# Routed experts of layer 0: 256-token tiles, weights split into fp16 parts and held stationary

### What is the reference?

```python
def body(acc, params):                      # once per expert, all in float32
    w1w, w1b, w2w, w2b, wgw, wgb, g = params
    y = gelu(einsum('bsd,fd->bsf', x, wgw) + wgb, approximate=False)   # D = 128, F = 512
    h = y * (einsum('bsd,fd->bsf', x, w1w) + w1b)
    out = einsum('bsf,df->bsd', h, w2w) + w2b
    return (acc + out * g[..., None], None)  # g is zero but for the token's two experts
```

### What was edited?

Tiles hold 256 tokens, and there are 40 of them (32 + 8) instead of 72. At the end of the attention of layer 0, ScalarE and VectorE split the loaded float32 weights, in 24 parts of 512 columns, into a high and a low fp16 half, in place. In `experts0` the products with the up weights hold 128x128 of weights stationary while 256 tokens move, three fp16 passes for one float32 product, so that hidden features come out on partitions: biases are then a column per partition (given to the activation, and to VectorE's multiply), and the four transposes of the hidden features are gone. The activations are split in two fp16 parts as well. The down product keeps tokens stationary, with 128 weight columns moving, in three fp16 passes. `tables` writes 256 zero rows behind each region, in 16 scatters instead of 8.

```diff
+def weight_part(g, k):
+    halves = g.w0[:, k, :].bitcast(F16)
+    return g.w0[:, SHIFT + k, :], halves[:, 0:SPLIT_PART], halves[:, SPLIT_PART:2 * SPLIT_PART]
...
-NT = 2 * NB + E0
+NT = NB + E0
...
 # attention of layer 0, end of VectorE's part (N_SPLIT = 24, SHIFT = 2)
+            for k in range(N_SPLIT):
+                full, high, low = weight_part(g, k)
+                dve.wait_ge(w0_high, k + 1)
+                V.scalar_tensor_tensor(low, full, W0_SCALE, high, ALU.mult, ALU.subtract).then_inc(w0_low, 1)
 # and of ScalarE's
+            act.wait_ge(g.weights0_in, 32 * NB)
+            for k in range(N_SPLIT):
+                full, high, low = weight_part(g, k)
+                if k >= SHIFT:
+                    act.wait_ge(w0_low, k - SHIFT + 1)
+                A.activation(high, full, ACT.Copy, scale=W0_SCALE).then_inc(w0_high, 1)
...
 # tables
-            for e in range(E0):
+            for e in range(2 * E0):
                 nc.gpsimd.indirect_dma_start(g.xs[:, :], bass.IndirectOffsetOnAxis(pad[:, e:e + 1], 0),
                                              g.zeros[:, :], None).then_inc(padded, 16)
...
 # experts0, TensorE
+            def up(c):
+                def work(h, p):
...
+                    if not (isinstance(j, int) and j < 1):
+                        pe.wait_ge(hid_ready, FC * j - FC + c + 1)
+                    for i in range(2):
+                        hi, lo = (w0[:, ds(expert[p] * 2 + i, 1), at:at + P].rearrange("p a f -> p (a f)") for at in (P * c, SPLIT_PART + P * c))
+                        to = psU[c][:, TP * i:TP * i + TP]
+                        T.matmul(to, hi, x_hi[:, p, :], start=True, stop=False)
+                        T.matmul(to, lo, x_hi[:, p, :], start=False, stop=False)
+                        last = T.matmul(to, hi, x_lo[:, p, :], start=False, stop=True)
+                    last.then_inc(up_done, 1)
...
+            def down(t):
+                def work(h, p):
...
+                    pe.wait_ge(low_ready, 2 * j + 2)
+                    wait_free(pe, yt_ready, j, 2)
+                    to = psY[p][:, P * t:P * t + P]
+                    for c in range(FC):
...
+                        T.matmul(to, h_hi, hi, start=c == 0, stop=False)
+                        T.matmul(to, h_hi, lo, start=False, stop=False)
+                        last = T.matmul(to, h_lo, hi, start=False, stop=c == FC - 1)
+                    last.then_inc(down_done, 1)
...
+            pipeline(pe, [(1, up(0)), (1, up(1)), (0, turn_x), (1, up(2)), (2, down(0)), (1, up(3)), (2, down(1))], NT, 4)
 # ScalarE: 256 columns each, but 512 in high
+            pipeline(act, [(2, high(1)), (1, gelu(0)), (1, gelu(1)), (0, x_copy), (1, gelu(2)), (1, high(0)), (1, gelu(3))], NT, 4)
 # VectorE: all of them scalar_tensor_tensor, 256 columns each, but 512 in low
+            pipeline(dve, [(2, low(1)), (1, multiply(0)), (1, multiply(1)), (0, x_low), (1, multiply(2)), (1, low(0)), (1, multiply(3)),
+                           (3, down_bias)], NT, 4)
```

More of the change, by code:

```diff
@@ L26 @@
 W_PART = 2 * NFT * P // NB
+X0_SCALE, W0_SCALE, H0_SCALE = 8.0, 64.0, 8.0
+SPLIT_PART = 512
+UP_PARTS, N_SPLIT, SHIFT = 2 * E0, 3 * E0, 2
 E_SCALE = 12 * 0.6931471805599453
-REGION = NB * P + P
-NT = 2 * NB + E0
+TP = 2 * P
+REGION = NB * P + TP
+NT = NB + E0
 ZERO_ROW = E0 * REGION
@@ L132, in _ @@
             sp.dma_start(g.rows[:, :], g.d_rows.partition_broadcast(P)).then_inc(rows_in, 16)
-            for to, of in ((g.cols[:, :], g.d_cols), (g.w_ctx[:, :], g.d_w_ctx), (g.ident16[:, :], g.d_ident16), (g.w_small[:, :], g.d_w_small)):
+            for to, of in ((g.cols[:, :], g.d_cols), (g.w_ctx[:, :], g.d_w_ctx), (g.ident16[:, :], g.d_ident16), (g.w_small[:, :], g.d_w_small),
+                           (g.b_col0[:, 0, :], g.d_b_col0)):
                 sp.dma_start(to, of).then_inc(loaded, 16)
@@ L136, in _ @@
             sp.wait_ge(zeroed, 1)
-            sp.dma_start(g.xs[ZERO_ROW:ZERO_ROW + P, :], g.zeros[:, :]).then_inc(loaded, 16)
+            for t in range(2):
+                sp.dma_start(g.xs[ZERO_ROW + P * t:ZERO_ROW + P * t + P, :], g.zeros[:, :]).then_inc(loaded, 16)
+                n += 16
             for i in range(4):
@@ L141, in _ @@
                 n += 0 if i else 16
-            sp.wait_ge(loaded, n + 16)
+            sp.wait_ge(loaded, n)
             sp.wait_ge(consts_in, 16)
@@ L214, in attention0 @@
         counted, place_steps, routed = sem("counted"), sem("place_steps"), sem("routed")
+        w0_high, w0_low = sem("w0_high"), sem("w0_low")
         block = ctx.enter_context(nc.Block())
@@ L226, in load_expert_weights @@
                 b = 2 * h + p
-                for to, of in (g.w_up0, g.d_w_up0), (g.w_down0, g.d_w_down0):
-                    part = E0 * to.shape[2] // NB
-                    sp.dma_start(to[:, :, :].rearrange("p e f -> p (e f)")[:, ds(part * b, part)],
+                flat = g.w0[:, :, :].rearrange("p k f -> p (k f)")
+                for first, of in (SHIFT * SPLIT_PART, g.d_w_up0), ((SHIFT + UP_PARTS) * SPLIT_PART, g.d_w_down0):
+                    part = E0 * of.shape[2] // NB
+                    sp.dma_start(flat[:, ds(part * b + first, part)],
                                  of.rearrange("p e f -> p (e f)")[:, ds(part * b, part)]).then_inc(g.weights0_in, 16)
-                part = E0 * 2 * F0 // NB
-                sp.dma_start(g.b_row0[:, :, :].rearrange("p e f -> p (e f)")[:, ds(part * b, part)],
-                             g.d_b_row0[ds(part * b, part)].partition_broadcast(P)).then_inc(g.biases0_in, 16)
             pipeline(sp, [(0, load_ctx), (0, load_expert_weights)], NB, 2)
@@ L522, in _ @@
                            (1, qkv_variances), (2, low_parts), (4, out_sums), (3, v_low)], NB, 10)
+            V.tensor_scalar(g.b_col0[:, 1, :], g.b_col0[:, 0, :], X0_SCALE * W0_SCALE, None, ALU.mult)
+            for k in range(N_SPLIT):
+                full, high, low = weight_part(g, k)
+                dve.wait_ge(w0_high, k + 1)
+                V.scalar_tensor_tensor(low, full, W0_SCALE, high, ALU.mult, ALU.subtract).then_inc(w0_low, 1)
         @block.scalar
@@ L740, in tables @@
                                                       sb("upto", [P, E0]), sb("upto2", [P, E0]))
-        pad_f, pad = sb("pad_f", [P, E0]), sb("pad", [P, E0], I32)
+        pad_f, pad = sb("pad_f", [P, 2, E0]), sb("pad", [P, 2 * E0], I32)
         past, te, used, hot = sb("past", [P, NT * E0]), sb("te", [P, NT]), sb("used", [P, NT]), sb("hot", [P, NT * E0])
@@ L759, in do @@
                 st.wait()
-            do(V.tensor_scalar(pad_f[:, :], g.run[:, :], g.consts[:, C_P:C_P + 1], None, ALU.add))
-            V.tensor_copy(pad[:, :], pad_f[:, :]).then_inc(pads_ready, 1)
+            do(V.tensor_scalar(pad_f[:, 0, :], g.run[:, :], g.consts[:, C_P:C_P + 1], None, ALU.add))
+            do(V.tensor_scalar(pad_f[:, 1, :], pad_f[:, 0, :], float(P), None, ALU.add))
+            V.tensor_copy(pad[:, :], pad_f[:, :, :].rearrange("p t e -> p (t e)")).then_inc(pads_ready, 1)
             do(V.tensor_tensor(count[:, :], g.run[:, :], g.consts[:, C_RUN:C_RUN + E0], ALU.subtract))
-            do(V.tensor_scalar(count[:, :], count[:, :], float(P - 1), None, ALU.add))
+            do(V.tensor_scalar(count[:, :], count[:, :], float(TP - 1), None, ALU.add))
             do(V.tensor_copy(tiles_i[:, :], count[:, :]))
-            do(V.tensor_scalar(tiles_i[:, :], tiles_i[:, :], 7, None, ALU.logical_shift_right))
+            do(V.tensor_scalar(tiles_i[:, :], tiles_i[:, :], 8, None, ALU.logical_shift_right))
             do(V.tensor_copy(tiles[:, :], tiles_i[:, :]))
@@ L787, in _ @@
             do(V.tensor_tensor(first[:, :], jrow, first[:, :], ALU.subtract))
-            do(V.tensor_scalar(first[:, :], first[:, :], float(P), None, ALU.mult))
+            do(V.tensor_scalar(first[:, :], first[:, :], float(TP), None, ALU.mult))
             do(V.tensor_scalar(row[:, :], tab[:, 0:NT], float(REGION), None, ALU.mult))
@@ L798, in _ @@
             pool.wait_ge(pads_ready, 1)
-            for e in range(E0):
+            for e in range(2 * E0):
                 nc.gpsimd.indirect_dma_start(g.xs[:, :], bass.IndirectOffsetOnAxis(pad[:, e:e + 1], 0),
                                              g.zeros[:, :], None).then_inc(padded, 16)
-            pool.wait_ge(padded, 16 * E0)
+            pool.wait_ge(padded, 32 * E0)
 def experts0(nc, g):
@@ L812, in sem @@
             return ctx.enter_context(nc.semaphore(name))
-        xt, xtT = sb("xt", [P, 2, P]), sb("xtT", [P, 2, P])
-        zg, y, z1, hid, hT, yt = (sb("zg", [P, 2, F0]), sb("y", [P, 2, F0]), sb("z1", [P, 2, F0]), sb("hid", [P, 2, F0]), sb("hT", [P, 2, F0]), sb("yt", [P, 2, P]))
-        w_up, w_down, b_row, b_down = g.w_up0, g.w_down0, g.b_row0, g.b_down0
+        xt, x_hi, x_lo = sb("xt", [P, 2, 2, P]), sb("x0_hi", [P, 2, TP], F16), sb("x0_lo", [P, 2, TP], F16)
+        y, hid = sb("y", [P, FC, TP]), sb("hid", [P, 2, FC, TP])
```

(129 more changed lines are left out.)

### Where does the old version spend its time?

The page is one execution under the profiler, slowest core; times in us unless marked ns, Lnnn a source line. Parts: engine busy times, 40 slices in busy tenths (PEclk is TensorE's granted clock), DMA queues, the critical chain, the costliest instruction groups (busy, mean ns, idle before and its releaser), DMA issues. The chain is left out here.

```text
span 1356.7 us, 31930 instructions
## 1 busy us (share of the span) xinstructions
PE 1179.6 (87%) x6576; PEld 718.0 (53%) x6577; DVE 1056.1 (78%) x3477; ACT 817.5 (60%) x1901; POOL 454.6 (34%) x661
## 2 busy tenths in 40 slices
PE   3899898999985299999995777777999999999998
PEld 1566666666664166666663655554444444444443
DVE  3789889988886466666664999998888888888886
ACT  2888888888884143434332433444777777777775
POOL 3567787777776200000003866662000000000000
PEclk9999555555555699999997555555999999999999
DMA  6111111111100111111112111110000000000000
GB/s 167 36 40 44 34 46 46 33 43 46 33 11 26 43 36 39 35 37 37 37 37 76 51 40 43 39 43 7 1 9 1 8 8 0 8 8 0 8 8 8
DMA packets 57789, 42.99 MB, mean 32 GB/s; under 512 B 7761, under 2 KB 54801, under 8 KB 57617
## 3 DMA queue, kind: packets, MB, share of 16 engines
q1 hardware_dynamic: 53248, 33.05, 8.8%
q0 software_dynamic: 4352, 8.92, 2.1%
q10 hardware_dynamic: 144, 0.52, 0.1%
HBM read 30.86 MB, written 11.60 MB: 31 GB/s over the span
## 5 line engine op out<-in xcount | busy, mean ns | idle before, releaser
L1486 DVE TENSOR_TENSOR hid<-psum,act_out 128x512 f32<-128x512 f32 x256 | 177.0, 691 | 68.9 <-ACT act_out L1449 68.9
L1449 ACT ACTIVATE act_out<-psum 128x512 f32<-128x512 f32 x256 | 152.9, 597 | 108.6 <-PE psum L1398 102.8
L1490 DVE TENSOR_TENSOR hid_lo<-hid,hid_hi 128x512 f16<-128x512 f32 x256 | 174.6, 682 | 5.1 <-ACT hid_hi L1455 5.1
L1016 POOL DMA_INDIRECT got<-ys,idx x64 | 67.2, 1049 | 302.7 <-DVE idx L1047 283.6
L1455 ACT ACTIVATE hid_hi<-hid 128x512 f16<-128x512 f32 x256 | 159.1, 621 | 0.0
L849 ACT ACTIVATE xtT<-psum 128x128 f32<-128x128 f32 x72 | 20.0, 278 | 175.2 <-PE psum L874 175.2
L942 DVE TENSOR_TENSOR hid<-y,z 128x512 f32<-128x512 f32 x72 | 49.8, 692 | 72.4 <-ACT y L855 72.4
L1387 PE MATMUL psum<-CWT,sel 128*128 (+1 forms) x256 | 97.6, 381 | 1.1 <-PEq L959 0.6
L1406 PE MATMUL psum<-hid_hi,W_hi 128*128 128x512 f16 x256 | 97.1, 379 | 0.5 <-DVE hid_lo L1490 0.5
L1396 PE MATMUL psum<-XT_hi,W_hi 128*128 (+1 forms) x256 | 97.5, 381 | 0.0
L1397 PE MATMUL psum<-XT_hi,W_lo 128*128 (+1 forms) x256 | 97.5, 381 | 0.0
(11 more groups left out here) (252 smaller groups left out, 3037.1 us busy)
## 6 DMA issues: line engine op xcount, KB each, us to landing
xt<-xs SPq DMA_DIRECT2D x72, 64.0 KB, 1.8
ys<-yt SPq DMA_DIRECT2D x72, 64.0 KB, 1.5
w_up<-in_w_up SPq DMA_DIRECT2D x32, 128.0 KB
b_row<-in_b_row SPq DMA_DIRECT2D x32, 128.0 KB, 3.4
stage<-in_w SPq DMA_DIRECT2D x32, 128.0 KB, 2.1
X<-in_x SPq DMA_DIRECT2D x4, 512.0 KB, 7.0
w_down<-in_w_down SPq DMA_DIRECT2D x32, 64.0 KB
out_x<-res SPq DMA_DIRECT2D x8, 256.0 KB, 2.3
```

Of the source, the lines that this page charges most:

```text
L1449: nc.scalar.activation(to, psU[f % 3][0:rows, :], ACT.Silu, scale=1 / (X_SCALE * W_SCALE)).then_inc(silu_ready, 1)
L1486: V.tensor_tensor(hid[:, f % 4, :], psW[f % 2][:, :], act_out[:, f % 2, :], ALU.mult).then_inc(hid_ready, 1)
L1490: V.tensor_tensor(hid_lo[:, f % 4, :], hid[:, f % 4, :], hid_hi[:, f % 4, :], ALU.subtract).then_inc(low_ready, 1)
```

### What were the times without the change?

| what | before |
|---|---|
| time, median of 3 runs | 1359.17 us (1358.99 to 1359.57) |
| span of the profiled execution | 1356.7 us |
| busy in the span | TensorE 87%, VectorE 78%, ScalarE 60%, GpSimd 34% |
| last send of the attention of layer 0 issued | 440.4 us |
| `tables`, first VectorE operation to the next block's first | 447.5 to 460.8 us |
| `experts0`, to the end of its last operation | 460.8 to 727.2 us |
| in 600 to 640 us, inside `experts0` | TensorE busy 38.03 us, VectorE 25.05, ScalarE 15.58; granted clock 1.00 |

### Faster or slower?

The kernel now needs 11.6% more time.

The changed kernel takes 1516.82 us (median of 4 runs, 1515.85 to 1518.19) against 1359.28 us: a ratio of 1.1162, 95% interval 1.1146 to 1.1177. It is 157.5 us slower where 32 us less were forecast. The profiled span grew from 1356.7 to 1514.6 us.

The account below looks back on a forecast made before the run. TensorE (4.7 us a tile) and VectorE (4.1) were taken as nearly equal bounds of the routed experts, at 5.1 us a tile. The sum was 1359 - 52 + 10 + 10 = 1327 us, range 1303 to 1356 us.

Parts of the forecast that it names:

- TensorE and VectorE become nearly equal, each with waits for the other, so I take 5.1 us a tile: Routed experts: TensorE 4.7 us, VectorE 4.1 us, taken as 5.1 us a tile; stage 214 us, 52 us less than before.
- The sums of work: Work per 256-token tile in the routed experts: TensorE 4.7 us, VectorE 4.1 us, ScalarE less.
- The way to a slower kernel that was named: Routed experts: single-buffered PSUM banks force turns, weight loads bound down products; 6.4 us a tile, kernel 1379 us; slower 0.11.
- The two additions ahead of the stage: Before the routed experts: eight more GpSimd scatters in `tables` add 10 us; VectorE's 17 us weight split leaves 10 us unhidden.

### Why was the prediction wrong?

The forecast was 1327 us, 32 us less than before; the kernel took 157.5 us more. The main cause of the outcome is a circle through the loads of the rows. In the changed kernel SyncE's queue has the store of an older tile in front of the load of the next one, that store waits for VectorE's last operation of the step, and TensorE's transposes, at whose outcome the whole step hangs, wait in the same step for that load. With the store moved back by one step alone the kernel took 1411.9 us instead of 1516.8, and TensorE's idle time in front of the transposes fell from 2.5 us a tile to zero. Moving the down bias to the front of VectorE's step instead gave the same 1411.6 us.

The second cause is TensorE's queue. With the store moved back, and a constant expert so that TensorE reads no number and calculates no address (which leaves out the choice of the expert), the kernel took 1304.3 us, 55 us less than before the change (1359.6 us in that comparison). The constant alone gave 18.7 us, the store moved back alone 104.9 us, both 212.5 us: some 89 us come back only when both causes are gone, since with the circle in place what TensorE saves is spent in its wait for the rows.

Point by point:

- The step that failed is "TensorE and VectorE become nearly equal, each with waits for the other, so I take 5.1 us a tile". Busy times were summed by engine, and 0.4 us a tile allowed for waits; the tile took 10.1 us, 2.5 us of them TensorE's wait for the rows. The loads have no term in the sum: the order of SyncE's queue was not followed, though the change moves the store from four steps behind the load to three, and the transposes from one step behind it into the same step. Only the store's move was taken back in a run; whether the transposes' move taken back would do as much was not tried.
- The sums of work were right in size. With both causes removed the tile took 4.5 us against the 4.7 us summed for TensorE, and TensorE was busy 39.05 us of 40. VectorE's multiplies took 484 ns (450 expected), its low fp16 parts of 512 columns 690 ns (700).
- What those sums lacked is the queue's work that no busy time counts: reads of the expert's number and address calculations, 2.9 us in a tile of 256 tokens. They were there before as well, fewer of them and among products of 0.28 to 0.64 us, with TensorE busy 38.03 us of 40. With the number read once for all tiles the kernel took 1305.4 us; how the 2.9 us are shared between reads and calculations stays open. The trace has 0.30 us for the record of a read and 0.47 us with the register work behind it. The Trainium skill gives a floor of about 600 ns for a `tensor_load`, the trace's name for such a read ("DMA: Bandwidth & Descriptors", section "Latency and other measured facts"); the two differ, and the measurement decides.
- The way to a slower kernel that was named, PSUM banks with one buffer that make the engines take turns and weight loads of 98 ns that bound the down products (6.4 us a tile), is not it. The banks are the same where the tile takes 4.5 us, and there the down products follow 0.055 us apart beside weight loads of 98 ns. In the changed kernel 32.0 us of TensorE's idle time in front of the up products were put down to VectorE's multiply. With a constant expert alone that idle time is 0.0 us, so it was the queue's reading and calculating: in one turn of the changed kernel the multiply ends at 655.81 us, while the read begins at 655.5 and its register work ends at 656.1, ahead of the up product at 656.53.
- The two additions ahead of the stage were sized well: 10 us for eight more scatters of zero rows, measured 10.6 us (the block `tables` grew from 13.3 to 23.9 us), and 10 us for the part of the weights' split that hides behind nothing, measured 8.6 us (`tables` begins at 456.1 instead of 447.5 us).
- The lower clock is a consequence and a small part. In the turns looked at the granted clock is 0.50 for some 3 us once TensorE works again behind the idle wait. With the wait filled by products it was 0.96 on average, and the tile still took 9.6 us, the kernel 1495.4 us; the stretch from the transposes to the end of the down bias took 5.8 us there instead of 6.4, so the clock costs some 0.6 us of a tile by this estimate.

The load itself takes 2.1 us from issue to landing for 128 KB, 1.8 us for the 64 KB of before: nothing is wrong with it but its place. The Trainium skill puts a fixed cost of some 2.0 us on a transfer ("DMA: Bandwidth & Descriptors", section "Anatomy of one DMA — SWDGE (gpsimd) path"), told there of transfers that GpSimd issues; these, issued by SyncE, come out near it.

### What carries over to other kernels?

When a software pipeline is rearranged, follow each queue that issues transfers in its own order: a load behind a store takes on whatever the store waits for, and the sum of busy times knows nothing of it. When products become shorter and more numerous, count the register work between them (reads of an index, addresses by a register), since products 0.1 us apart have nothing to hide it behind. A loss with two causes in one loop shows little of the second until the first is removed, so the causes are to be removed together as well as one by one.

### What did the runs show of the hardware that was not expected?

One change of order on SyncE, or on VectorE, moved 105 us without changing any work. Weights addressed by a register that stays the same cost TensorE no more than a constant address, within the 1.1 us between two single runs (1305.4 against 1304.3 us), while reading the register anew and calculating from it in each of the 40 tiles cost 107.6 us. And a wait that the trace puts down to another engine's operation can be the waiting engine's own queue: 32.0 us in front of the up products bore VectorE's name, and vanished when TensorE read no number and calculated no address in the loop.
